# Attention layer and routed FFN on eight cores: the projections and the attention of a core as one stage of 544 two-head steps

### Which function is being tuned?

```python
# x: (4, 4096, 1024), 16 heads, d_head 64
q1, q2 = (x_bigram @ W1_q), (x_bigram @ W2_q)      # x_bigram: x beside x shifted by one row, each result (B, T, 16, 4)
L_q = exterior(q1, q2)                             # 6 products p1[i]*p2[j] - p1[j]*p2[i], divided by their norm
L_k = exterior(x @ W1_k, x @ W2_k); JL_k = L_k @ _J6.T
attn = softmax(causal(einsum('bqhc,bkhc->bhqk', L_q, JL_k) * 6 ** -0.5))
out = einsum('bhqk,bkhd->bqhd', attn, x @ W_v + b_v) @ W_o + b_o
x = layernorm(x + out)
x = layernorm(x + moe(x, w_router, w_gate, w_up, w_down))   # top 2 of 8 experts, hidden 1408
```

### What does the change do?

The two blocks `phase_a` and `phase_b` become one, `phase_ab`. All engines walk the same list of iterations: 47 (`PRE`) without steps, 544 steps, and 54 behind them. A planner (`_plan`) fills `TASKS[iteration]` with side work, at most one part per iteration (two in group 0), and each engine does its share of an iteration's tasks between steps.

- A step is two heads (`p` and `p + 8`) by 512 query columns. Key tiles of the diagonal with fewer columns are put together in one step (`pieces_of`), so a pair has 8g + 5 steps: 5, 13, 21 and 29.
- Scores: the two heads lie in two row halves of 64 partitions (`KT`, `QZ`); one exponential takes both, 1024 columns. PSUM has two score buffers of two banks.
- V products: V columns of 64 for each head into two column halves of one bank (`pAV`); row sums by a matmul with 64 columns of ones into two column halves of another (`pSum`). Products run three steps behind the scores (`LAG`), one more at a pair's start.
- At a pair's end VectorE copies both accumulators, takes the reciprocal in four parts and multiplies, in six slots (`read_out`). The sums' chain over TensorE and ScalarE is gone.
- x and shifted x arrive transposed from the host, and GpSimd's DMAs load them as bf16. The transposes of x are gone. Exterior products are made for four tiles at once (`exterior`: six products, one to three subtractions, a square, a sum, a maximum, over 64 x 1, 2, 3 or 6 elements), 12 times; the heads' transposes are four of 128x128 for four tiles.
- Side work: K, Q and V of the next group; W_o, layernorm, transposes, router, choice, placing and sends of the group before; the last group's behind the last step. It has two PSUM buffers; a piece waits until the piece two before it has been taken by VectorE.
- GpSimd adds W_o's bias to x (`ab`) and makes the low part (`lo`).
- W0 of the experts is loaded in group 3, not at the start of `phase_d`.

Parts of side work as the planner places them (a V or W_o half has two parts, a Q tile two, a K tile one):

| | iterations | V parts | K | Q | W_o parts | tiles' chains | head transposes |
|---|---|---|---|---|---|---|---|
| ahead of the steps | 47 | 31 | 8 | 8 | | | 3 |
| group 0 | 40 | 33 | 8 | 8 | | | 3 |
| group 1 | 104 | 32 | 8 | 8 | 16 | 4 | 3 |
| group 2 | 168 | 32 | 8 | 8 | 16 | 4 | 3 |
| group 3 | 232 | | | | 16 | 4 | |
| behind the steps | 54 | | | | 16 | 4 | |

```diff
+SG_STEPS = [8 * g + 5 for g in range(NG)]
+STEPS = 8 * sum(SG_STEPS)
+LAG = 3
+NP = 5
+NX = 3
+NS = 3
...
+def pieces_of(g, s):
+    K = 8 * g
+    if s < K + 2:
+        return [(s, 0, 512, 0)]
+    if s < K + 4:
+        return [(s, 128, 384, 0), (s + 4, 384, 128, 384)]
+    return [(K + 4, 256, 256, 0), (K + 5, 256, 256, 256)]
+def attend_at(n):
+    g, p, s = locate(n)
+    return n + LAG + (1 if s == 0 and n else 0)
...
+    PARTS = {"k": 1, "q": 2, "v": 2, "wo": 2}
+    CHAIN = ("tk", "th", "tl", "rt", "rk", "fs")
...
+    def cap(t):
+        if t < PRE or t >= PRE + STEPS:
+            return 1
+        return 2 if locate(t - PRE)[0] == 0 else 1
...
+    def follow(t, kind, i):
+        if kind == "k" and i % 4 == 3:
+            push(t, "ex", i // 4)
+            push(t + 3, "nr", i // 4)
+            push(t + 6, "sc", i // 4)
+            push(t + 8, "tk", i // 4)
...
+        if kind == "q" and i + 2 < NSLOT:
+            push(t, "xp", i + 2)
+        if kind == "v" and i % 2 and i // 2 + NX < NKT:
+            push(t, "xl", i // 2 + NX)
+        if kind == "tk" and i >= 8:
+            g = i - 8
+            for p in range(2):
+                P = 8 * g + p
+                push(max(t + 1, PRE + pair_first(P) - 6), "sp", P)
+        if kind == "wo" and i % 2:
+            qt = i // 2
+            push(t + 1, "rs", qt)
+            push(t + 3, "nm", qt)
+            push(t + 3, "lo", qt)
+            push(t + 6, "th", qt)
+            push(t + 9, "tl", qt)
+        if kind == "tl":
+            push(t + 2, "rt", i)
+        if kind == "rt":
+            push(t + 1, "rx", i)
+            push(t + 4, "ch", i)
+            push(t + 7, "rk", i)
+        if kind == "lo" and i + 3 < NSLOT:
+            push(t + 2, "ab", i + 3)
+        if kind == "rk":
+            push(t + 1, "sd", i)
+    def group_tiles(g, t0, span):
+        a = 8 * g
+        seq = [("k", 0), ("q", 0), ("v", 0), ("k", 1), ("v", 1), ("k", 2), ("q", 1), ("v", 2), ("k", 3), ("v", 3),
+               ("k", 4), ("q", 2), ("v", 4), ("k", 5), ("k", 6), ("q", 3), ("k", 7), ("v", 5), ("v", 6), ("v", 7)]
+        for j, (kind, i) in enumerate(seq):
+            t = t0 + j * span // len(seq)
+            if kind == "k":
+                push(t, "k", a + i)
+            elif kind == "q":
+                push(t, "q", 4 * g + i)
+            else:
+                push(t, "v", 2 * (a + i))
+                push(t, "v", 2 * (a + i) + 1)
+    def chain(g, t0, gap):
+        for i in range(4):
+            qt = 4 * g + i
+            push(t0 + i * gap, "wo", 2 * qt)
+            push(t0 + i * gap, "wo", 2 * qt + 1)
...
+    for g in range(NG):
+        start = PRE + pair_first(8 * g)
+        n = 8 * SG_STEPS[g]
+        if g < NG - 1:
+            group_tiles(g + 1, start, n - (24 if g else 10))
+        if g:
+            chain(g - 1, start + 11, (7, 7, 12, 16)[g])
+        for p in range(8):
+            P = 8 * g + p
+            if p >= 2:
+                push(PRE + pair_first(P) - 5, "sp", P)
+        run(start + n)
+    chain(NG - 1, PRE + STEPS + 12, 6)
+    run(10 ** 9)
+PRE = 47
...
+    pS = [ps("pS%d" % i, [128, 1024], F32) for i in range(2)]
+    pAV = ps("pAV", [128, 512], F32)
+    pSum = ps("pSum", [128, 512], F32)
+    side_ps = [ps("side%d" % i, [128, 512], F32) for i in range(2)]
+    side_bf = [side_ps[i][:].bitcast(BF16) for i in range(2)]
...
+            gq.dma_start(out=wkq_sb[:], in_=wkq_h).then_inc(wkq_in, 16)
+            load_x(0)
+            load_xp(0)
+            for dc in range(0, 8, 2):
+                gq.dma_start(out=wv_sb[:, dc:dc + 2, :], in_=wv_h[:, dc:dc + 2, :]).then_inc(wv_in[dc // 2], 16)
+            load_x(1)
+            load_x(2)
+            load_xp(1)
...
+                    if kind == "ab":
+                        gq.wait_ge(xq_in[i % 3], 16 * (i // 3 + 1))
+                        gq.wait_ge(bias_in, 32)
+                        gq.tensor_tensor(xy[i % 3][:], xy[i % 3][:], bob[:], ALU.add).then_inc(xb, 1)
+                    if kind == "lo":
+                        gq.wait_ge(xf, i + 1)
+                        if i:
+                            gq.wait_ge(side, SER["tl", i - 1] + 1)
+                        gq.tensor_tensor(xlo_t[:], xy[i % 3][:], xsc[:, i % NS, 0:D], ALU.subtract).then_inc(xlo, 1)
...
+                if it == PRE + pair_first(24) + 12:
+                    gq.wait_ge(side, SER["v", 63] + 1)
+                    for e in range(NE):
+                        gq.dma_start(out=WB0[:, e, :], in_=wgu_h[0][:, e, :]).then_inc(w_in[0], 16)
...
+            def scores(n):
+                g, p, s = locate(n)
+                if s == 0:
...
+                if n >= 2:
+                    te.wait_ge(expd, n - 1)
+                q = QZ[(8 * g + p) % 3]
+                for kc, qo, w, po in pieces_of(g, s):
+                    for i in range(2):
+                        r = slice(64 * i, 64 * i + 64)
+                        ins = te.matmul(pS[n % 2][:, 512 * i + po:512 * i + po + w], KT[r, kc * 128:(kc + 1) * 128],
+                                        q[r, qo:qo + w], start=True, stop=True)
+                ins.then_inc(score, 1)
+            def attend(n):
+                g, p, s = locate(n)
+                P = 8 * g + p
+                lastone = s == SG_STEPS[g] - 1
+                te.wait_ge(expd, n + 1)
+                if s >= 8 * g:
+                    te.wait_ge(masked, mask_count(n) + 1)
+                if s == 0 and P:
+                    te.wait_ge(av_free, P)
+                if p == 0 and s >= 8 * g:
+                    te.wait_ge(side_free, max(max(SER["v", 2 * kc], SER["v", 2 * kc + 1]) for kc, _, _, _ in pieces_of(g, s)) + 1)
+                if n == 0:
+                    te.wait_ge(setup, 1)
+                for kc, qo, w, po in pieces_of(g, s):
+                    for i in range(2):
+                        ins = te.matmul(pAV[64 * i:64 * i + 64, qo:qo + w], V[:, kc, p + 8 * i, :],
+                                        PT[n % NP][:, 512 * i + po:512 * i + po + w],
+                                        start=(s == 0), stop=lastone, skip_group_check=True)
+                for kc, qo, w, po in pieces_of(g, s):
+                    for i in range(2):
+                        ins = te.matmul(pSum[64 * i:64 * i + 64, qo:qo + w], ones[:],
+                                        PT[n % NP][:, 512 * i + po:512 * i + po + w],
+                                        start=(s == 0), stop=lastone, skip_group_check=True)
+                ins.then_inc(av, 1)
+            def open_side(kind, i):
+                k = SER[kind, i]
+                if k >= 2:
+                    te.wait_ge(side_free, k - 1)
+                return k % 2
...
+                elif kind == "v":
+                    t, nh = i // 2, i % 2
+                    te.wait_ge(x_in[t % NX], tile_loads(t))
+                    for dc in range(4 * part, 4 * part + 4):
+                        if i == 0:
+                            te.wait_ge(wv_in[dc // 2], 16)
+                        ins = te.matmul(side_ps[b][:], xT[t % NX][:, dc, :], wv_sb[:, dc, nh * 512:(nh + 1) * 512],
+                                        start=(dc == 0), stop=(dc == 7))
+                    if part:
+                        ins.then_inc(side, 1)
...
+            for it in range(LAST_ITER):
+                n = it - PRE
+                if 0 <= n < STEPS:
+                    scores(n)
+                if n >= 0:
+                    for m in todo[n]:
+                        attend(m)
+                for kind, i, part in TASKS.get(it, ()):
+                    if (kind, i) in SER:
+                        piece(kind, i, part)
...
+                    s.wait_ge(score, n + 1)
+                    if n >= NP:
+                        s.wait_ge(av, freed(n - NP))
+                    s.activation(PT[n % NP][:], pS[n % 2][:], AF.Exp, bias=0.0, scale=SCALE).then_inc(expd, 1)
...
+            def read_out(P, step):
+                if step == 0:
+                    v.drain()
+                    v.wait_ge(av, pair_first(P) + SG_STEPS[P // 8])
+                    v.tensor_copy(avs[:], pAV[:])
+                    v.tensor_copy(ss[:], pSum[:]).then_inc(av_free, 1)
+                elif step < 5:
+                    c = slice(128 * (step - 1), 128 * step)
+                    v.drain()
+                    v.reciprocal(ss[:, c], ss[:, c])
+                else:
+                    g = P // 8
+                    if P >= 10:
+                        lastqt = 4 * ((P - 10) // 8) + 3
+                        v.wait_ge(side, SER["wo", 2 * lastqt + 1] + 1)
+                    v.drain()
+                    v.tensor_tensor(attnT[P % 10][:], avs[:], ss[:], ALU.mult).then_inc(attn_done, 1)
...
+            def take(kind, i):
+                v.drain()
+                k = SER[kind, i]
+                b = k % 2
+                v.wait_ge(side, k + 1)
...
+                elif kind == "v":
+                    t, nh = i // 2, i % 2
```

(67 more changed lines are left out.)

1107 lines of the change are left out of this document (485 added, 622 removed).

### What does the profiler show before the change?

The page is one execution under the profiler, slowest core; times in us unless marked ns, Lnnn a source line. Parts: engine busy times, 40 slices in busy tenths (PEclk is TensorE's granted clock), DMA queues, the critical chain, the costliest instruction groups (busy, mean ns, idle before and its releaser), DMA issues. The chain is left out here.

```text
span 2985.9 us, 43203 instructions; the slowest of 8 cores (2954.8 to 2985.9 us)
## 1 busy us (share of the span) xinstructions
PE 1837.8 (62%) x11754; PEld 1065.3 (36%) x11754; DVE 989.2 (33%) x3668; ACT 880.6 (29%) x1873; POOL 334.5 (11%) x415
## 2 busy tenths in 40 slices
PE   3444444332354377538885488884148999998883
PEld 1222222222111222213332233331046888985662
DVE  2444444555333622351123511114413222320025
ACT  0000000000143066407773178881012111112223
POOL 0000000000000000010000100000133110107772
PEclk9777776555566677758887589886568999999997
DMA  5011011122200100010000200001475777788667
GB/s 89 30 34 36 29 36 36 58 84 71 48 1 11 51 14 1 15 54 8 1 1 15 61 1 1 1 1 34 77 151 107 137 137 133 122 159 186 131 147 232
DMA packets 102146, 189.60 MB, mean 63 GB/s; under 512 B 18729, under 2 KB 63425, under 8 KB 101920
## 3 DMA queue, kind: packets, MB, share of 16 engines
q0 software_dynamic: 44128, 101.84, 19.0%
q1 hardware_dynamic: 57792, 85.02, 9.4%
HBM read 224.56 MB, written 40.21 MB: 89 GB/s over the span
## 5 line engine op out<-in xcount | busy, mean ns | idle before, releaser
L608 ACT ACTIVATE PT<-pS 128x512 bf16<-128x512 f32 (+3 forms) x1280 | 584.4, 532 | 226.7 <-PE pS L511 217.1
L991 PE MATMUL pGU<-W,XT 128*128 x4524 | 555.5, 278 | 52.1 <-issue 51.9
L528 PE MATMUL pAV<-PT,Vs 128*128 128x512 bf16 (+3 forms) x1280 | 441.8, 382 | 107.8 <-DVEq L647 51.8
L991 PEld LDWEIGHTS pGU<-W,XT 128*128 128x128 bf16 x4524 | 435.3, 99 | 149.0 <-issue 93.0
L511 PE MATMUL pS<-LQZ,JLKT 128*128 128x512 bf16 (+3 forms) x1280 | 425.2, 394 | 38.2 <-DVEq L657 34.4
L646 DVE TENSOR_TENSOR PT<-PT,masks_g 128x128 bf16<-128x128 bf16 x512 | 115.4, 225 | 614.0 <-ACT PT L608 580.5
L528 PEld LDWEIGHTS pAV<-PT,Vs 128*128 128x128 bf16 x1280 | 132.2, 103 | 357.3 <-issue 335.3
L210 PE MATMUL pTk<-ident,Lsc 128*6 128x128 bf16 x768 | 28.7, 301 | 304.3 <-DVEq L304 304.3
L350 ACT ACTIVATE rln<-ssb 128x16 f32<-128x16 f32 x48 | 10.4, 217 | 689.3 <-DVEq L289 689.3
L511 PEld LDWEIGHTS pS<-LQZ,JLKT 128*128 128x128 bf16 x1280 | 129.5, 103 | 216.0 <-issue 185.5
L229 PE MATMUL pV<-wvks,xT 128*128 128x512 bf16 (+1 forms) x768 | 190.6, 424 | 0.0
(11 more groups left out here) (192 smaller groups left out, 1763.8 us busy)
## 6 DMA issues: line engine op xcount, KB each, us to landing
W<-w_gu POOLq DMA_DIRECT2D x88, 512.0 KB, 18.0
xa<-x_kv SPq DMA_DIRECT2D x32, 512.0 KB, 3.3
W<-w_dn POOLq DMA_DIRECT2D x32, 512.0 KB, 6.0
xa<-xq SPq DMA_DIRECT2D x16, 512.0 KB, 3.3
xa<-xq_prev SPq DMA_DIRECT2D x16, 512.0 KB, 3.3
xqr<-xq SPq DMA_DIRECT2D x16, 512.0 KB, 3.5
out_q<-og SPq DMA_DIRECT2D x16, 512.0 KB, 3.4
hsp<-hT SPq DMA_DIRECT2D x63, 128.0 KB, 5.0
```

The source lines that it names most:

```text
L528: te.matmul(pAV[i][:, off:512], Vflat[:, c0:c0 + 128], PT[n % 4][:, 0:512 - off], start=(kc == 0), stop=(kc == kmax(g) - 1)).then_inc(av, 1)
L608: s.activation(PT[n % 4][:, 0:512 - off], pS[n % 3][:, off:512], AF.Exp, bias=0.0, scale=SCALE).then_inc(expd, 1)
L991: return te.add_instruction(mybir.InstMatmult(name=nc.get_next_instruction_name(), start_tensor_calc=first, stop_tensor_calc=final, tile_s ...
```

### How fast was the old version?

| | us |
|---|---|
| median of 3 runs (2996.58 to 3023.66) | 2999.24 |
| the profiled execution's own time | 2988.05 |
| its span on core 1, the slowest | 2985.9 |
| spans of all cores | 2954.8 to 2985.9 |
| PE busy (share of the span) | 1837.8 (62%) |
| PE weight loads | 1065.3 (36%) |
| DVE (VectorE) | 989.2 (33%) |
| ACT (ScalarE) | 880.6 (29%) |
| POOL (GpSimd) | 334.5 (11%) |

### What happened to the run time?

The kernel now needs 37.9% less time.

Over ten runs each, the changed kernel has a median of 1874.24 us (1857.14 to 1906.83), the kernel before 3001.81 (2988.34 to 3029.96). The ratio is 0.6213, 95% interval 0.618 to 0.6245. The profiled execution took 1857.9 us, the span of its slowest core, core 5, is 1856.4.

The account below looks back on a forecast made before the run. No engine was full in the 2139 us ahead of the expert stage; TensorE and VectorE took turns, ScalarE bound between diagonals. Sum: 78 + 815 + 66 + 9 + 846.9 - 15 = 1800 us; range 1640 to 2080.

Parts of the forecast that it names:

- step stage: The 544 steps: groups of 722 us plus 24 for pair ends, 24 for queueing and 45 for clock, 815 us.
- pair ends, queueing, clock: Step stage allowances: 24 us for accumulator copies, 24 for engines tying in group 1, 45 for TensorE's clock below full.
- rival 1: Steps: each shape switch drains the array, 0.27 us; 1955 us; sign, bare group-3 step over 1.1 us; chance 0.2.
- I take the nearest, 0.29: VectorE's pair read-out: each 128x128 reciprocal costs 0.29 us, like a plain operation, with ends 0.16 and 1.22.
- 1 us for 24 pairs: Pair ends in the steps: the next pair's products wait 1 us for the accumulators' copies, 24 us in all.
- rival 3: Steps: VectorE's order bounds; 195 us more, 1995 us, 96 of it stalls; sign, TensorE waits longest for VectorE's takes; chance 0.2.
- First step at 78: Start: W_v lands at 33.5 us, V parts with K and Q follow, and the first step comes at 78 us.
- It lies on the path only if it delays a load: GpSimd's new bias and low-part work, with no row for its speed, was off the path unless it delayed a load.
- −15: Expert stage: loading W0 during group 3 takes 15 us off the first gather's 19.37 us, ends 0 and 16.

Follow-up runs that it names:

- read-out-first run: In the changed kernel, VectorE copies both accumulators before, not behind, the masks and takes at a pair's end; median 1838.61 us, ratio 0.6165 to the kernel before.
- W0 late: In the changed kernel, W0's eight loads moved back to the start of the expert stage; ratio 0.6248 to the kernel before.

### Why the prediction came out as it did

The forecast of 1800 was 74 us under the median of 1874 and 56 under the profiled execution (1857.9 to 1802). The range held it, and the step works as forecast, but the total lies so near in part by luck: in groups 0 and 1 errors of opposite sign cancel (below). Of the 56, the start has 20, the steps 21, the stretch behind them 12 and the expert stage 3. By its terms, on core 5:

| | predicted | measured |
|---|---|---|
| first scores | 78 | 98.1 |
| group 0 / 1 / 2 / 3 | 109 / 161 / 216 / 236 | 115 / 212 / 253 / 254 |
| pair ends, queueing, clock | 24 + 24 + 45 | in the groups |
| step stage | 815 | 836 |
| last scores | 893 | 932 |
| last product to the end of the sends | 75 | 87 |
| expert stage | 832 | 835 |
| first gate matmul | 1030 | 1051 |

- *The step on both engines: right.* Halves overlap and start some 0.004 us apart, a switch is 0.08 to 0.10 us for the 0.12 taken, TensorE's bare step 0.87 for 0.89, ScalarE's 0.90 to 0.92 for 0.92. The median step of group 3 is 0.92, under the 1.1 us of rival 1's sign. The Trainium skill's rule in TensorEngine Tiling (Array Packing), "Key Properties", that a change of tiling mode drains the engine, by which it would have come out like rival 1 at 1955 us, isn't borne out at that price: a change costs at most a tenth of a microsecond here.
- *"I take the nearest, 0.29": wrong.* The reciprocal is 0.953 us. The nearest row by kind of operation was no guide, the other end of the range was. An estimate worked from the Trainium skill, VectorE: DVE Perf Modes, "Walkthrough: the 8-slice pipeline in each mode", was 1.07 and some 50 us more in groups 0 and 1; with the reciprocals cut short these groups lose 40.7, so this case bears that reading out. That group 0 came out at 115 where 117 were forecast with its pair ends, and group 1 at 212 where 221 were with all its allowances, is luck: at 0.953 the reciprocals would have added 21 us to each forecast, so the rest was too large by 23 and 30. In group 0 it was VectorE's own list: busy 82.7 us, 52 without the reciprocals, where the list had 100 with its drains.
- *"1 us for 24 pairs": too small.* 25 waits of 48.1 us in all. The copies stand behind masks and takes, which by the read-out-first run makes 16 us of it, on the path. 26.8 of the 48.1 lie in group 0 and fall to 9.7 with short reciprocals, so this term and the reciprocals are in part one.
- *Group 2: too short in its waits, not in its step.* 216 and some 20 of allowances were forecast, 253 came. The 48 steps with a V or W_o part have a median of 1.84 us, as forecast (0.65 + 0.86 + 0.36 = 1.87), and a mean of 2.08 (core 5), with single ones up to 6.3. In groups 1 to 3 TensorE waited 87 us on this core: 31 for VectorE ahead of side matmuls, 21 for the accumulators' copies, 17 for masks and 17 for ScalarE. The first of these lead, as rival 3's sign had it, but they are a third of the 96 us that it asked for.
- *"First step at 78": wrong.* DMA is busy all the time to 60 us, a tile of x stands behind W_o, and VectorE's setup and GpSimd's additions hold the rest. The prediction had listed only W_v's landing.
- *"It lies on the path only if it delays a load": wrong.* GpSimd's work costs some 24 us, by the run that made it small, and the wait of 4.65 us ahead of the first scores is for a stretched operation of VectorE and not for a load.
- *After the last step: 12 short.* The first W_o matmul comes 6.5 us after the last product, as taken; the chains then meet a clock of 0.63. Whether that is the whole 12 no run shows.
- *"−15" for W0: the gather as said, the end not.* It lands after 3.5 us instead of 19.4, and the gain at the end is a quarter of it or nothing. At the second batch of transposes most is still there (43 us after the first gather on core 5, against 55 with W0 late); where it goes behind that no run shows.
- *Two slips of its figures changed little.* The 452 us of groups 2 and 3, if all were TensorE's, would grow by 24 at a clock of 0.95, where 17 were added. And 2988.05 isn't inside the spread of the three runs, which starts at 2996.58.

### What carries over to other kernels?

Price an operation that the trace lacks at both ends, and where one end would make another engine the bound, carry that end through the sum instead of the one that looks most alike. When stages are merged, write down for the start every load in the queues ahead of the first one needed, and every wait at the head of each engine's program: one hold removed from the start only uncovered the next, and the gain came when they went together. Put the instruction that frees an accumulator ahead of the work that can wait; here that was worth 16.6 us. When a total comes out right, look at its terms: two of these groups were right by errors that cancel.
